# Dispatch in a mixture-of-experts layer: batches of two tiles, six send buffers, the norm's root on the vector engine

## The diff under test

Each dispatch goes in nine batches: two of one tile, then seven of two tiles. Route works on a whole batch, with the two largest probabilities taken by maxima instead of all pairs compared. The norm goes in groups of one, one, two and then four tiles, with its root by a bit trick and three Newton steps on DVE; DVE also takes over the subtraction of the weights. Normalised rows are written straight into one of six send buffers, from which PE transposes them; slot rows, outputs and some inputs of the last sum now share that memory. The second layer's first norm and route come after the last attention tile.

```diff
+SEND_RING = 6
+XT_RING = 4
+BATCHES = ((0,), (1,), (2, 3), (4, 5), (6, 7), (8, 9), (10, 11), (12, 13), (14, 15))
+MOST = max(len(b) for b in BATCHES) * SUB
+BATCH_OF = [b for b, ts in enumerate(BATCHES) for _ in ts]
+GROUPS = ((0,), (1,), (2, 3), (4, 5, 6, 7), (8, 9, 10, 11), (12, 13, 14, 15))
+GROUP_OF = [g for g, ts in enumerate(GROUPS) for _ in ts]
+WIDEST = max(len(g) for g in GROUPS) * SUB
+ROUTE_STEPS = 26
+LOGITS_READ, SAFE_STEP, MASK_STEP, WEIGHT_STEP = 2, 5, 19, 22
+NORM_STEPS = 15
+RSQRT_MAGIC = float(0x5F3759DF)
...
-        rows = ring(ROW_RING, "rows", [P, JS, ROW])
-        y_out = ring(OUT_RING, "y_out", [P, JS, P])
+        rows = [send[i // 4].rearrange("p w s d -> p (w s) d")[:, JS * (i % 4):JS * (i % 4 + 1), :] for i in range(ROW_RING)]
+        y_out = [send[2].rearrange("p w s d -> p (w s) d")[:, JS * i:JS * (i + 1), 0:P] for i in range(OUT_RING)]
         y_to = ring(OUT_RING, "y_to", [P, JS], I32)
-        y_in = ring(Y_RING, "y_in", [P, SUB, PICKS, P])
+        y_in = ring(2, "y_in", [P, SUB, PICKS, P]) + [
+            send[i].rearrange("p w s d -> p (w s d)")[:, 0:SUB * PICKS * P].rearrange("p (s w d) -> p s w d", s=SUB, w=PICKS)
+            for i in range(4, SEND_RING)]
 
         q_silu = silu_g[0][:]
         k_silu = silu_g[1][:].rearrange("p (s d) -> p s d", s=SUB)
...
-            return (f * TILES_OF + t // 2 + 1) * SUB * PICKS * 16
+            n = f * tiles + t
+            return (n // SEND_RING + 1) * SUB * PICKS * 16 if n >= 0 else 0
...
-            norm_scale(0, 0)
-            norm_scale(1, 1)
...
-            def split_low(e):
-
-                pool.wait_ge(split_hi, split_expert(e))
-                pool.tensor_tensor(w_gu[:, e, 1, :], w_raw[e % 2][:], w_gu[:, e, 0, :].bitcast(F32),
-                                   ALU.subtract).then_inc(split_lo, 1)
-
             def ffn_tile(f, t):
-                r = f * tiles + t
-                par = t % 2
-                if t + 2 < tiles:
-                    norm_scale((FFN2 if f else FFN1) + t + 2, par)
-                pool.wait_ge(route_step, (r + 1) * ROUTE_STEPS)
-                pool.wait_ge(send_done, r + 1)
+                b = BATCH_OF[t]
+                i = t - BATCHES[b][0]
+                pool.wait_ge(route_step, (batch_no(f, b) + 1) * ROUTE_STEPS)
+                pool.wait_ge(row_tail_done, f * tiles + t + 1)
+                pool.wait_ge(send_copied, f * tiles + t + 1)
                 for w in range(PICKS):
                     for j in range(SUB):
+                        k = i * SUB + j
                         pool.indirect_dma_start(
-                            x_rows, bass.IndirectOffsetOnAxis(ap=send_to[par][:, w, j:j + 1], axis=0),
-                            send[par][:, w, j, :], None).then_inc(sent[par], 16)
-                if f == 0 and 1 <= t < EXPERTS:
-                    split_low(t)
+                            x_rows, bass.IndirectOffsetOnAxis(ap=send_to[b % 2][:, w, k:k + 1], axis=0),
+                            send[ring_of(f, t)][:, w, j, :], None).then_inc(sent[ring_of(f, t)], 16)
 
             def slot_tile(f, s):
...
+            def send_normalised(f, t):
+
+                g = GROUP_OF[t]
+                i = (t - GROUPS[g][0]) * SUB
+                act.wait_ge(norm_step, (group_no(f, g) + 1) * NORM_STEPS)
+                wait_count(act, sent[ring_of(f, t)], sent_count(f, t - SEND_RING))
+                for j in range(SUB):
+                    k = i + j
+                    last = act.activation(send[ring_of(f, t)][:, 0, j, 0:P], x_sub(t, j), ACT.Identity,
+                                          bias=ffn_shift[g % 2][:, k:k + 1], scale=ffn_rstd[g % 2][:, k:k + 1])
+                last.then_inc(send_xn_done, 1)
+
+            def send_second(f, t):
+                k = ring_of(f, t)
+                act.wait_ge(send_xn_done, f * tiles + t + 1)
+                act.activation(send[k][:, 1, :, 0:P], send[k][:, 0, :, 0:P], ACT.Copy).then_inc(send_copied, 1)
+
+            def route_silu(f, b):
+                n = len(BATCHES[b]) * SUB * ROUTED
+                act.wait_ge(route_step, batch_no(f, b) * ROUTE_STEPS + SAFE_STEP)
+                act.activation(z_silu[:, 0:n], z_safe[:, 0:n], ACT.Silu).then_inc(z_silu_done, 1)
+
+            def high(f, t):
+                xT_high(m_tile(f, t), 2 * (f * tiles + t - XT_RING) + 2 if t >= XT_RING else 0)
+
+            def normalise_batch(f, b):
+                for t in BATCHES[b]:
+                    send_normalised(f, t)
+                    send_second(f, t)
+
+            def dispatch(f):
+                normalise_batch(f, 0)
+                high(f, 0)
+                if f == 0:
+                    split_high(0)
+                normalise_batch(f, 1)
+                for b, ts in enumerate(BATCHES):
+                    ahead = BATCHES[b + 1] if b + 1 < len(BATCHES) else ()
+                    route_silu(f, b)
+                    if ahead:
+                        high(f, ahead[0])
+                    for c in range(HALVES):
+                        silu(f * tiles + ts[0], c)
+                    if len(ahead) > 1:
+                        high(f, ahead[1])
+                    if len(ts) > 1:
+                        for c in range(HALVES):
+                            silu(f * tiles + ts[1], c)
+                    for t in ts:
+                        if f == 0 and 1 <= t < EXPERTS:
+                            split_high(t)
+                        if f == 0 and t == tiles - 3:
+                            act.wait_ge(attn_loaded, 64)
+                            act.activation(attn_hi[:], attn_raw[:, 0:3 * P], ACT.Copy).then_inc(split_hi, 1)
+                    if b + 2 < len(BATCHES):
+                        normalise_batch(f, b + 2)
...
+            def dispatch(f):
+                transpose_ffn(f, 0)
+                if f == 0:
+                    pe.wait_ge(split_lo, SPLIT_ROUTER)
+                router(f, 0)
+                if f == 0:
                     pe.wait_ge(split_lo, split_expert(0))
-                gate_up(n, 0, t % 2)
-                if not last:
-                    ranks(n)
-                gate_up(n, 1, t % 2)
-                if not last:
-                    router(f, t + 1)
-                if t > 0:
-                    down_shared(f, t - 1)
-                if t == tiles - 2:
-                    ranks(n + 1)
-                if last:
-                    down_shared(f, t)
+                    pe.wait_ge(consts_ready, 2)
+                for b, ts in enumerate(BATCHES):
+                    ahead = BATCHES[b + 1] if b + 1 < len(BATCHES) else ()
+                    if ahead:
+                        transpose_ffn(f, ahead[0])
+                    gate_up_tile(f, ts[0])
+                    if b > 0:
+                        down_shared(f, ts[0] - 1)
+                    ranks(f, b)
+                    if ahead:
+                        router(f, ahead[0])
+                    if len(ahead) > 1:
+                        transpose_ffn(f, ahead[1])
+                    if len(ts) > 1:
+                        gate_up_tile(f, ts[1])
+                        down_shared(f, ts[0])
+                    if len(ahead) > 1:
+                        router(f, ahead[1])
+                down_shared(f, tiles - 1)
...
+            def norm(f, b):
+
+
+                ts = GROUPS[b]
+                n = len(ts) * SUB
+                base = group_no(f, b) * NORM_STEPS
+                for i, t in enumerate(ts):
+                    if f == 0 and t in x_waits:
+                        dve.wait_ge(*x_waits[t])
+                    for j in range(SUB):
+                        op = dve.bn_stats(stats[:, i * SUB + j, :], x_sub(t, j))
+                op.then_inc(norm_step, 1)
+                rstd_, shift_ = ffn_rstd[b % 2][:, 0:n], ffn_shift[b % 2][:, 0:n]
+                var_, half, y, yy = var[:, 0:n], minus_half_var[:, 0:n], guess[:, 0:n], square[:, 0:n]
+                for step in range(1, NORM_STEPS):
+                    dve.wait_ge(norm_step, base + step)
+                    if step == 1:
+                        for k in range(n):
+                            op = dve.bn_aggr(means[:, k, :], stats[:, k, :])
+                    if step == 2:
+                        op = dve.tensor_scalar(var_, means[:, 0:n, 1], EPS, None, ALU.add)
+                    if step == 3:
+                        op = dve.tensor_scalar(half, var_, -0.5, None, ALU.mult)
+                    if step == 4:
+                        op = dve.tensor_scalar(y.bitcast(I32), var_.bitcast(I32), -0.5, RSQRT_MAGIC, ALU.mult, ALU.add)
+                    if step in (5, 8, 11):
+                        op = dve.tensor_tensor(yy, y, y, ALU.mult)
+                    if step in (6, 9, 12):
+                        op = dve.tensor_tensor(yy, yy, half, ALU.mult)
+                    if step in (7, 10):
+                        op = dve.scalar_tensor_tensor(out=y, in0=yy, scalar=1.5, in1=y, op0=ALU.add, op1=ALU.mult)
```

(135 more changed lines are left out.)

430 lines of the change are left out of this document (157 added, 273 removed).

## The computation

```python
def _layernorm(x, eps=1e-05):
    return (x - mean(x)) / sqrt(var(x) + eps)

def _L0_ffn_ref(x, ...):
    shared = (silu(x @ shared_gate.T) * (x @ shared_up.T)) @ shared_down.T
    probs = sigmoid(x @ router_w.T + routing_bias)
    scores, indices = top_k(probs, 2)
    scores = scores / sum(scores)
    # for each of the two experts e of a row
    combined += score[e] * ((silu(x @ gate_w[e]) * (x @ up_w[e])) @ down_w[e])
    return shared + combined

x = x + 0.5 * _L0_ffn_ref(_layernorm(x), ...)
x = x + _L0_attn_ref(_layernorm(x), ...)
x = x + 0.5 * _L0_ffn_ref(_layernorm(x), ...)
```

## Baseline

| | |
|---|---|
| median of 3 runs | 1152.0 us (1143.22 to 1152.26) |
| profiled execution | 1141.51 us, its span 1139.8 us |
| PE busy | 769.2 us (67%) |
| DVE busy | 628.8 us (55%) |
| POOL busy | 660.0 us (58%) |
| ACT busy | 479.2 us (42%) |
| scatters to `x_rows` (L408) | 256, 249.4 us busy, 97.6 us idle ahead of them |

### Profiler output for the unedited kernel

How to read it: one execution, slowest core, us unless ns; L and a number is a source line. 1 busy time by engine, 2 the same in 40 slices (tenths; PEclk the granted TensorE clock), 3 DMA queues, 4 the chain that set the end, 5 groups by cost and what they waited for, 6 DMA issues and landing times.

```text
span 1139.8 us, 18271 instructions
## 1 busy us (share of the span) xinstructions
PE 769.2 (67%) x5188; PEld 690.0 (61%) x5188; DVE 628.8 (55%) x2120; ACT 479.2 (42%) x871; POOL 660.0 (58%) x713
## 2 busy tenths in 40 slices
PE   4666666558888888627766677666638888888720
PEld 3455554457888878626665556555438888888720
DVE  5666667624444444446676676776644444444435
ACT  3434334135555555424444433333305555555410
POOL 2777777715555555535566477777644565555530
PEclk9877888879989998969889978798769998999975
DMA  8111111222222222131110011111122232223249
GB/s 263 50 62 58 52 43 43 68 74 80 85 76 82 78 76 77 56 120 56 56 56 19 3 46 46 43 48 45 43 80 76 80 87 75 80 80 85 69 144 326
DMA packets 61777, 87.94 MB, mean 77 GB/s; under 512 B 12848, under 2 KB 43568, under 8 KB 61680
## 3 DMA queue, kind: packets, MB, share of 16 engines
q1 hardware_dynamic: 44400, 51.09, 15.3%
q0 software_dynamic: 17280, 35.69, 9.6%
HBM read 43.82 MB, written 42.91 MB: 76 GB/s over the span
## 4 chain that ended last, share of the span: by engine, by line
PE 35%; DVE 20%; issue 18%; POOL 12%; DMA 4%; another core or an unknown queue 3%; ACT 3%; SPq 2%; DVEq 0%; ACTq 0%; POOLq 0%
PE y_bank L699 9%; POOL x_rows L408 6%; PE g_bank L592 4%; PE u_bank L594 4%; PE u_bank L593 3%; PE u_bank L592 3%; PE g_bank L594 3%; PE g_bank L593 3%; DMA y_in<-y_rows 3%; POOL rstd L373 2%; POOL phi_k L427 2%; DVE stats L789 2%; PE u_bank L744 1%; DVE h L815 1%
## 5 line engine op out<-in xcount | busy, mean ns | idle before, releaser
L420 POOL DMA_INDIRECT y_rows<-y_out,y_to x284 | 271.8, 957 | 242.9 <-DVE y_out L1029 134.4
L408 POOL DMA_INDIRECT x_rows<-send,send_to x256 | 249.4, 974 | 97.6 <-issue 72.4
L1019 DVE TENSOR_TENSOR h<-silu_g,u_bank 128x512 f32<-128x512 f32 x142 | 97.6, 687 | 163.3 <-ACT silu_g L527 94.3
L699 PE MATMUL y_bank<-w_dn,h 128*128 x1136 | 159.9, 286 | 8.3 <-DVE h L1019 8.0
L513 ACT ACTIVATE slot_gu<-w_gu 128x1024 fp32r x142 | 150.3, 1058 | 35.4 <-issue 30.5
L699 PEld LDWEIGHTS y_bank<-w_dn,h 128*128 128x128 f32 x1136 | 147.9, 202 | 10.6 <-issue 10.6
L467 ACT ACTIVATE xn<-x,shift,rstd 128x128 f32<-128x128 f32 x192 | 79.1, 482 | 176.7 <-DVE shift L803 176.7
L592 PE MATMUL g_bank<-xT_hi,slot_gu 128*128 128x256 f32 x284 | 94.8, 334 | 72.4 <-DVE xT_lo L1010 61.6
L600 PE MATMUL tr_bank<-ident,xn 128*128 128x128 f32 x192 | 43.6, 369 | 135.9 <-ACT xn L467 134.7
L600 PEld LDWEIGHTS tr_bank<-ident,xn 128*128 128x128 f32 x192 | 29.3, 185 | 141.4 <-ACT xn L467 109.9
L592 PEld LDWEIGHTS g_bank<-xT_hi,slot_gu 128*128 128x128 f32 x284 | 56.8, 200 | 83.2 <-DVE xT_lo L1010 70.4
(11 more groups left out here) (159 smaller groups left out, 1927.6 us busy)
## 6 DMA issues: line engine op xcount, KB each, us to landing
rows<-x_rows SPq DMA_DIRECT2D x142, 130.0 KB
y_in<-y_rows SPq DMA_DIRECT2D x32, 512.0 KB, 4.0
y_rows<-y_out,y_to POOLq DMA_INDIRECT x284
x<-x_in SPq DMA_DIRECT2D x16, 256.0 KB, 7.2
x_rows<-send,send_to POOLq DMA_INDIRECT x256
out<-x SPq DMA_DIRECT2D x16, 256.0 KB, 3.5
w_raw<-w_experts SPq DMA_DIRECT2D x9, 256.0 KB
x_rows<-pad SPq DMA_DIRECT2D x16, 130.0 KB
```

What stands on the lines that cost most here:

```text
L408: pool.indirect_dma_start(x_rows, bass.IndirectOffsetOnAxis(ap=send_to[par][:, w, j:j + 1], axis=0), send[par][:, w, j, :], None).then_inc ...
L420: pool.indirect_dma_start(y_rows, bass.IndirectOffsetOnAxis(ap=y_to[k][:, j:j + 1], axis=0), y_out[k][:, j, :], None).then_inc(y_sent[k], 16)
L699: last = pe.matmul(y_bank[par][:, j * P:(j + 1) * P], h[par][0][:, c * ROWS + j * P:c * ROWS + (j + 1) * P], w_dn[:, bass.ds(e, 1), c, :]. ...
L1019: dve.tensor_tensor(h[par][0][:], silu_g[par][:], u_bank[par][:], ALU.mult).then_inc(slot_h_done, 1)
```

## On the chip

New time over old: 1.0505, so slower.

The changed kernel takes 1209.63 us (median of 10 runs, 1196.74 to 1212.5) where the kernel before, on the same chips, takes 1149.83 us (1143.22 to 1152.52). The ratio is 1.0505, with an interval of 1.0468 to 1.0542: 5% slower. The forecast was 1117 us.

The account below looks back on a forecast made before the run. The prediction took POOL's scatters to set the pace of both dispatches. Savings of 38 and 31 us, less 30 for starting gaps and 12 for the late start, plus 8 for pads, made 35 us faster: 1117 us, range 1094 to 1138.

Parts of the forecast that it names:

- POOL sets the pace and loses 2 to 3 us a tile: Expert dispatches: without norm and split on POOL, a tile falls from 13.3 (first layer) and 12.2 us (second) to 10.1.
- If later batches are always ready, a tile costs 10.1 us: Both dispatches: eight scatters of 1.26 us set a tile's time, saving 38 us in the first and about 31 in the second.
- The slower way that was named: Both dispatches: a pair's chain on DVE and ACT takes 26 us, outlasting 20.2 us of scatters; 1165 us; slower given 0.04.
- Two gaps at the start, 15 us a layer: Start of each dispatch: two single tiles can't feed POOL, leaving two gaps, together 15 us in each layer.
- A late start of the second dispatch, 12 us: Second dispatch: norm and first route no longer overlap attention; first scatter 20 us after the last attention add, not 8.
- 8 for pads and tail: End of each dispatch: writing the pads falls under the last pair's scatters, an estimated 4 us gained per layer.

## Looking back

### Why the prediction was wrong

**The main cause.** The work that the change took from POOL, the norm's power and the weight split, had broken POOL's scatters into groups of eight with 2 to 3 us between them. Without it, POOL issues a pair's sixteen scatters in one run of 20.3 us. In the later part of such a run, and for 2 to 4 us behind it, PE is held back: matmuls that wait for nothing start 0.7 to 2.1 us apart, and the semaphores that PE moves for DVE and ACT come late, by 6.7 and 13.2 us in the pair from 119.8 to 147.0 us. DVE and ACT need them just then for the next pair's targets. So that pair's chain, an estimated 15.1 us of work, gets 12.1 us of holds on top, and POOL waits for it. A pair takes 28.4 us on the average instead of 20.3, twelve times: 97 us. That covers the whole miss, 1209.6 - 1117 = 93 us. How many of the 97 us the holds make is estimated, not measured: pauses put on POOL won back 43.

What shows it: with three useless powers, about 3 us, put on POOL between the two tiles of a pair and nothing else changed, the kernel took 1166.8 us instead of 1209.6 (1.0157 times the kernel before instead of 1.0505). More work on the engine that sets the pace made it 43 us faster; with one power it took 1182.2 us, and with a 0.20-us addition after every second scatter 1180.6. And in a kernel of nothing but scatters and independent chains on PE, DVE and ACT, PE fell from 137 wait-free matmuls in 15 us to 15 in 15.9 us under sixteen scatters. It takes the other engines too: under eight scatters PE made 9 matmuls in 5.1 us beside the chains of DVE and ACT, and 39 when these had ended.

**POOL sets the pace and loses 2 to 3 us a tile: right while the scatters run.** Inside a run they stand 1.27 us apart, 10.2 us a tile as forecast (10.1), and each costs 0.97 us, as before. A tile was 13.3 and 12.2 us before, so the work taken off is worth what was said.

**"If later batches are always ready, a tile costs 10.1 us": the step that failed.** It was a condition, and it was priced as if it held: 38 and 31 us of gain. It needed the next pair's norm, route and ranks to end within 20.3 us. By their instructions they would have (an estimated 15.1 us, and 19.6 with a norm of four tiles), so summing durations from the trace gave no warning. What was missing is that these durations had been read under scatters with pauses, and the change removed the pauses. Instead of 198.5 and 188.8 us the two dispatches took 225.6 and 226.4.

**The slower way that was named, a pair's chain of 26 us and 1165 us in all: right in form, too small, and for another reason.** The chain does outlast the scatters, but not because of its instructions: in the pairs DVE is busy for 50% of the time, PE for 61%, ACT for 28%. Its price was also summed too low. Two single tiles with their gaps (35 us), six steps of 26 us and a last pair of 19 make 210 us a dispatch, which is not "as long as before" but 12 and 21 us longer; with the late start that is about 1197 us, not 1165. A slower kernel was given a 4% chance; with the pauses unpriced, that was too little.

**Two gaps at the start, 15 us a layer: right.** They cost 14.8 and 15.7 us.

**A late start of the second dispatch, 12 us, less 8 for pads and tail: right, nearly so in each term.** The first scatter comes 19.4 us after the last attention add, which starts at 663.4 us of the changed kernel, where 20 were forecast; before it was 8.1. From a dispatch's last scatter to the first load of the slots it is 3.5 and 3.6 us where it was 9.7 and 8.9, a gain of 11.5 us where 8 were forecast.

```profile
663.38 0.69 DVE L1185 TENSOR_TENSOR x<-y_bank,x 128x512 f32<-128x512 f32 x1 [2.36 <-PE y_bank L814]
```

**What was ruled out.** A wait in which POOL's queue stands while scatters run: with POOL waiting for the route's last step alone, and DVE for copies and row tails, the kernel still took 1203.9 us. The batch table's pairs alone: with sixteen single tiles it took 1211.0 us, but there the norm's groups of four make tiles ready two at a time, so the scatters came in runs of sixteen again; that run decides nothing else. Slower scatters or a crowded DMA: the scatters' median is 967 ns where it was 958, and the DMA engines are 14% busy in the pairs. TensorE's clock was lower in the pairs than before (granted 0.73 of full speed, 0.81 before), but with the three powers it was 0.74 and the kernel 43 us faster, so it isn't the main cause.

**What stays open.** What the scatters and the other engines share isn't shown, nor why PE's semaphores come late while DVE's own steps run on. Every time here comes from an execution that was recorded along with its span and clock, and the record itself thins under scatters: in the kernel of scatters and chains all 77 semaphore increments of DVE's chain from 185 to 205 us are in the trace, but only 32 of 75 from 243.7 to 288 us, under 32 scatters. So no run here shows whether the holds need the recording. How fast this dispatch would be with no holds at all wasn't tried. With three powers in each pair the long waits for PE are hardly fewer, 158 us instead of 186, and how much of the 14 us that are left to the kernel before they make isn't known.

### What to carry to other kernels

Work on the engine that issues indirect scatters may be what spaces them. Before moving it away, look at what the others do during a long run of scatters: wait-free instructions that start 0.7 us or a multiple of it apart are the mark of it in the trace. Waits on "another core or an unknown queue" point to it as well, but their share of the chain says little about the cost: it was 12% in the changed kernel and 13% in the one with pauses, which was 43 us faster. In the pair looked at there, POOL had work left when the wait ended. And where a forecast says "if the next batch is always ready", compare the engine's new, denser run with the chain beside it, and give that condition its own price.

### What the runs showed of the hardware

Under a run of indirect scatters (128 rows of 520 bytes each, one every 1.27 us on POOL), other engines' instruction starts come in steps of 0.70 us. In the kernel of scatters and chains PE was held from 6.5 us after the first scatter, DVE and ACT from 12 us. With all three held under 32 scatters DVE and ACT started one instruction per 1.4 us and PE one per 2.1 to 2.8 us, as if one service handed out a start every 0.70 us in turn. That is a reading of the steps, not something that a run shows by itself; that PE was hardly held under eight scatters once DVE and ACT had stopped (39 matmuls in 5.1 us instead of 9) fits it. All were released 2.4 to 5.6 us after the last scatter's start. A pause of about 3 us after every eight scatters kept DVE and ACT free altogether there. In the kernel of the layers DVE and ACT were late because the semaphores that PE moves were: all of their 38 long waits around the dispatches, 186 us, are for these.

TensorE's granted clock was 1.00 (2.4 GHz) in the stretch without scatters and in held stretches of about 5 us. In the held stretches of 15.9 and 37.8 us, where PE made 15 and 23 matmuls, it was 0.63 and 0.56, a mean of the two levels that lies near the lower one (1.2 GHz). So a long hold can cost some of the clock as well.

The Trainium skill's page "SBUF — State Buffer", section "Who interferes with whom", says that DMA never contends with a compute engine; it speaks of the memory's ports. The trace agrees for the length of an instruction (a held matmul under eight scatters takes 0.27 or 0.36 us, a free one 0.28), but not for its start: 137 matmuls in 15 us fell to 23 in 37.8 us while POOL issued scatters. Whether ports have a part in that no run shows. Where the sentence is read for starts as well, the measurement decides.
